# A graph network and LSTM kernel: a pipelined GNN, another order at the end of the tridiagonal stage, and state copies on ScalarE

### What does this kernel compute?

```python
h = relu(layernorm(x))
# layer 1: spectral GNN
deg = sum(A, 0) + sum(A, 1) - diag(A)
L_norm = d_inv_sqrt[:, None] * (diag(deg) - A) * d_inv_sqrt[None, :]
_, U = eigh(L_norm)
agg = einsum('mn,bnd->bmd', U.T, h)
out = relu(agg @ W1 + b1) @ W2 + b2
x = x + einsum('nm,bmd->bnd', U, out)
# layer 2
h = relu(layernorm(x))
h = relu(einsum('ts,bsh->bth', adj, h @ Wg0 + bg0))
h = relu(einsum('ts,bsh->bth', adj, h @ Wg1 + bg1))
for p in range(1, 5):        # windows of p steps
    nw = T // p
    wins = h[:, :nw * p, :].reshape(B * nw, p, H)
    last = lstm_last(Wih[p-1], Whh[p-1], bih[p-1], bhh[p-1], wins)
    h = h.at[:, arange(nw) * p + (p - 1), :].set(last.reshape(B, nw, H))
x = x + h
```

### What does the change do?

- The tail: the last grid rows' dependent pairs of operations alternate on VectorE with the operations that stood ahead of them, and GpSimd's last row count comes after its shifts of rows. Of the 16 comparison blocks (column index against count) six are made on ScalarE with Sign, and are added with weight 0.5 and an offset.
- ScalarE's order: the sum of squares of the weights goes before the first pass's sign counts, the row variances of x after them; the layer norm's factors are formed in row 20 of the second pass instead of row 3.
- The GNN: the stages of the chunks are interleaved on all engines. ScalarE copies the second layer's output; its bias goes into x as U b2, added by GpSimd. Half of the copies of the mixed rows go to ScalarE. There are 8 matmuls on constants where there were 30.
- The first LSTM unit's products for gates I and G, and their activations, are issued ahead of the last two chunks' state product and state.
- The copies of the early states into the output's layout go from GpSimd to ScalarE, after the tanh of steps 1 and 2 of the last LSTM; layouts are walked in time order.

The core of the diff (of the functions that are only rewritten per chunk, the calls are shown):

```diff
-FACTORS_AT = 3
+FACTORS_AT = 20
...
+SIGNED = 6
...
+        def by_time(view):
+            return view.rearrange("p b w -> p w b")
...
-            count_rows(N // COUNT_ROWS - 2, 0)
-            count_rows(N // COUNT_ROWS - 2, 1)
+                if k == MASKS_AT + 4 * LEVELS:
+                    pool.memset(half16, 0.5).then_inc(warm_consts, 1)
+                    pool.memset(offset16, SIGNED / 2.0).then_inc(warm_consts, 1)
...
+            count_rows(N // COUNT_ROWS - 2, 0)
+            count_rows(N // COUNT_ROWS - 2, 1)
...
-            gp.wait_ge(h_ready, PLAN[SKIPS]['units0'] + H_AHEAD)
-            for h in range(2):
-                for part in range(2):
-                    new = last_H[:, h * LSTM_HALF:(h + 1) * LSTM_HALF, part, :].rearrange("p b (w r) -> p b w r", r=SKIPS)
-                    old = Hv[:, :, h, part, :].rearrange("p (w r) b -> p b w r", r=SKIPS)
-                    pool.tensor_copy(new[:, :, :, 0:SKIPS - 1], old[:, :, :, 0:SKIPS - 1]).then_inc(early_states, 1)
+            gp.wait_ge(term_ready, 1)
+            for j in range(GROUP):
+                chunk = rows4(X[:, j * CW:(j + 1) * CW])
+                pool.tensor_tensor(chunk, chunk, b2_term[:, :].unsqueeze(1).to_broadcast([N, CB, N]), ALU.add).then_inc(x_biased, 1)
...
-            row_sums_of_x()
+            row_sums_of_x(0, NB // 2)
+            act.wait_ge(consts, 22)
+            act.wait_ge(grid_above_ready, 1)
+            for i in range(GRID - SIGNED, GRID):
+                A_.activation(grid_above[:, i * N:(i + 1) * N], col_index[:, :], ACT.Sign, bias=neg_counts[:, i:i + 1]).then_inc(grid_signed, 1)
+            row_sums_of_x(NB // 2, NB)
             shift_inner(0)
...
-            row_variances_of_x()
+            weight_squares()
             early_signs_of(0)
             shift_inner(1)
+            row_variances_of_x()
...
-            weight_squares()
             early_signs_of(1)
...
+            act.wait_ge(hidden_psum, 1)
+            A_.copy(b2_term[:, :], bank[7][:, 0:N]).then_inc(term_ready, 1)
+
+            def hidden_layer(j):
+                act.wait_ge(hidden_psum, j + 2)
+                A_.activation(slot_b[j], bank[j][:, :], ACT.Relu, bias=b1_col).then_inc(hidden_ready, 1)
+
+            def output_layer(j):
+                act.wait_ge(mlp_psum, j + 1)
+                A_.copy(slot_a[j], bank[4 + j][:, :]).then_inc(mlp_ready, 1)
+
+            hidden_layer(0)
+            hidden_layer(1)
+            output_layer(0)
+            hidden_layer(2)
+            output_layer(1)
+            hidden_layer(3)
+            output_layer(2)
+            output_layer(3)
+
...
+            normalise(0)
+            normalise(1)
+            mixed_rows(0)
+            act.wait_ge(ln_var_ready, 2)
+            ln_std(NB // 2, NB)
+            act.wait_ge(ln_scales, 6)
+            normalise(2)
+            mixed_rows(1)
...
+            graph_hidden(0)
+            graph_hidden(1)
             A_.activation(sign_tmp[:, 51:52], small[:, 30:31], ACT.Sigmoid)
-
-
-            def gates(z, it, a, s):
+            graph_hidden(2)
+            graph_hidden(3)
+            state(0)
+            state(1)
+
...
+            def early_state(h, part):
+                act.wait_ge(h_ready, PLAN[SKIPS]['units0'] + H_AHEAD)
+                new = last_H[:, h * LSTM_HALF:(h + 1) * LSTM_HALF, part, :].rearrange("p b (w r) -> p w r b", r=SKIPS)
+                old = Hv[:, :, h, part, :].rearrange("p (w r) b -> p w r b", r=SKIPS)
+                A_.copy(new[:, :, 0:SKIPS - 1, :], old[:, :, 0:SKIPS - 1, :]).then_inc(early_states, 1)
...
-
+                        if z == SKIPS and s in (1, 2):
+                            early_state(s - 1, a)
+
+            gates(1, 0, 0, 0, 0, 2)
+            state(2)
+            state(3)
             for it in range(0, ITERS[1]):
-                gates(1, it, 0, 0)
+                gates(1, it, 0, 0, 0 if it > 0 else 2)
...
-            for i in range(GRID):
-                pe.wait_ge(grid_above_ready, i // (GRID // 4) + 1)
-                last = mm(bank[2][:, 0:1], grid_above[:, i * N:(i + 1) * N], ones16[:, :], start=i == 0, stop=i == GRID - 1)
...
+            mm(bank[2][:, 0:1], warm_weights[:, :], offset16, stop=False)
+
+            def add_compared(part):
+                compared = (GRID - SIGNED) // 2
+                pe.wait_ge(grid_above_ready, part + 2)
+                for i in range(part * compared, (part + 1) * compared):
+                    mm(bank[2][:, 0:1], grid_above[:, i * N:(i + 1) * N], ones16[:, :], start=False, stop=False)
+
+            def add_signed(first, end):
+                for i in range(first, end):
+                    pe.wait_ge(grid_signed, i + 1)
+                    at = (GRID - SIGNED + i) * N
+                    last = mm(bank[2][:, 0:1], grid_above[:, at:at + N], half16, start=False, stop=i == SIGNED - 1)
+                return last
+
+            add_compared(0)
+            add_signed(0, SIGNED - 2)
+            add_compared(1)
+            last = add_signed(SIGNED - 2, SIGNED)
             last.then_inc(index_ready, 1)
 
             pe.wait_ge(taus_ready, 1)
...
+            mm(bank[7][:, 0:N], U_T[:, :], b2_row[:, :]).then_inc(hidden_psum, 1)
...
+            hidden_product(0)
+            hidden_product(1)
+            output_product(0)
+            hidden_product(2)
+            output_product(1)
+            back_product(0)
+            back_product(1)
+            hidden_product(3)
+            output_product(2)
+            output_product(3)
+            back_product(2)
+            back_product(3)
+
+            keep_warm(*[CW] * 6, warm_bank=bank[3])
...
+            mix_product(0)
+            mix_product(1)
+            graph_product(0)
+            graph_product(1)
+            mix_product(2)
+            mix_product(3)
+            second_product(0)
+            second_product(1)
+            graph_product(2)
+            graph_product(3)
+            state_product(0)
+            state_product(1)
+            second_product(2)
+            second_product(3)
+
+            def first_gate(gi):
+                m = GATE_BLOCK[gi]
+                mm(unit(bank[gi], 1), gate_weights[:, m * N:(m + 1) * N],
+                   H_times[:, 0:HALF, 0:LSTM_HALF]).then_inc(gate_psum, 1)
+
+            pe.wait_ge(weights_split, 2 + SPLIT // CW)
+            pe.wait_ge(state_ready, 2)
+            first_gate(I_)
+            first_gate(G_)
+            state_product(2)
+            state_product(3)
+            first_gate(O_)
...
+            FIRST, LAST = GRID_ROWS, N - 1
+            EARLY = LAST - 1 - (N - COUNT_ROWS)
+            dve.wait_ge(tail_shifted, 1)
+            tail_pivot(FIRST)
             dve.wait_ge(beta_ready, STEPS)
             D.tensor_scalar(signs[:, 1:STEPS + 1].bitcast(I32), betas[:, 0:STEPS].bitcast(I32), SIGN_BIT, ONE_BITS,
                             ALU.bitwise_and, ALU.bitwise_or).then_inc(tri_ready, 1)
+            tail_recip(FIRST)
+            dve.wait_ge(row_copied, STEPS + 1)
             D.tensor_scalar(betas[:, STEPS:STEPS + 1], x_row[:, N - 1:N], -1.0, None, ALU.mult).then_inc(tri_ready, 1)
...
+            tail_recip(FIRST + 4)
+            flags_done = ops(stt(grid_flags[:, 0:EARLY * GRID], grid_pivots[:, (N - COUNT_ROWS) * GRID:(LAST - 1) * GRID], 0.0,
+                                 grid_flags[:, 0:EARLY * GRID], ALU.is_lt, ALU.add))
+            tail_pivot(LAST - 1)
+            after(flags_done)
+            counts_done = ops(D.tensor_reduce(grid_counts[:, :], grid_flags[:, :].rearrange("p (k s) -> p s k", s=GRID), AX_X, ALU.add))
+            tail_recip(LAST - 1)
+            after(counts_done)
+            row_done = ops(count_row(LAST - 1, grid_counts[:, :]))
+            tail_pivot(LAST)
+            after(row_done)
+            dve.wait_ge(grid_pivot, N)
+            then(count_row(LAST, grid_counts[:, :]))
+            D.tensor_scalar(neg_counts[:, :], grid_counts[:, :], -1.0, 0.5, ALU.mult, ALU.add).then_inc(grid_above_ready, 1)
+            compared = (GRID - SIGNED) // 2
+            for i in range(2):
+                part = slice(i * compared, (i + 1) * compared)
...
+            row_statistics(0)
+            add_residual(1)
+            row_statistics(1)
+            dve.wait_ge(stats_ready, 2)
+            means_done = ln_variance(0, NB // 2)
+            add_residual(2)
+            ln_factors(2, 0, NB // 2, means_done)
+            row_statistics(2)
+            add_residual(3)
+            row_statistics(3)
+            dve.wait_ge(stats_ready, GROUP)
+            means_done = ln_variance(NB // 2, NB)
...
+            first_bias(0)
+            first_bias(1)
+            mixed_rows(2)
+            mixed_rows(3)
+            second_bias(0)
+            second_bias(1)
+            first_bias(2)
+            first_bias(3)
+            second_bias(2)
+            second_bias(3)
...
-                        product = by_batch(product)
```

(177 more changed lines are left out.)

76 lines of the change are left out of this document (20 added, 56 removed).

### What does the profiler show before the change?

How to read it: one execution, slowest core, us unless ns; L and a number is a source line. 1 busy time by engine, 2 the same in 40 slices (tenths; PEclk the granted TensorE clock), 3 DMA queues, 4 the chain that set the end, 5 groups by cost and what they waited for, 6 DMA issues and landing times.

```text
span 533.4 us, 10920 instructions; the slowest of 8 cores (528.7 to 533.4 us)
## 1 busy us (share of the span) xinstructions
PE 444.6 (83%) x2475; PEld 280.7 (53%) x2475; DVE 464.8 (87%) x2972; ACT 370.0 (69%) x1539; POOL 188.3 (35%) x746
## 2 busy tenths in 40 slices
PE   8999999999999999999974831626747999999794
PEld 3555555655666656666644621515314757446482
DVE  5999999999999999999999997996997584788875
ACT  3888888888888898888884268655801246777572
POOL 4246656655556556666673100000004000000400
PEclk9999999999999999999995555656879999999889
DMA  5500000000000000000000000000000000000002
GB/s 116 149 1 2 1 2 1 2 2 1 2 0 3 2 1 2 2 1 2 2 1 2 1 1 1 1 1 2 1 1 1 0 2 1 1 0 1 1 1 80
DMA packets 6105, 5.24 MB, mean 10 GB/s; under 512 B 244, under 2 KB 5016, under 8 KB 6040
## 3 DMA queue, kind: packets, MB, share of 16 engines
q1 hardware_dynamic: 6040, 4.54, 3.3%
HBM read 3.49 MB, written 1.05 MB: 9 GB/s over the span
## 4 chain that ended last, share of the span: by engine, by line
PE 52%; DVE 38%; ACT 6%; issue 3%; POOL 1%; DVEq 0%; POOLq 0%; ACTq 0%
PE bank L873 51%; DVE work L1202 14%; DVE step_cols L1202 3%; DVE work L1356 2%; DVE work L1433 1%; DVE work L1435 1%; DVE work L1492 1%; ACT normal_turned L690 1%; DVE grid_recip L1296 1%; ACT work L851 1%; ACT sign_scratch L714 1%; DVE work L1673 1%; DVE ident_x_odd L1202 1%; DVE work L1671 1%; DVE work L1490 1%
## 5 line engine op out<-in xcount | busy, mean ns | idle before, releaser
L873 PE MATMUL bank<-ones,warm_weights 128*128 128x512 f16 (+1 forms) x608 | 175.7, 379 | 9.5 <-DVE work L1202 7.0
L873 PE MATMUL bank<-work 128*128 128x1 f32 (+46 forms) x672 | 128.7, 294 | 6.2 <-ACT work L726 2.5
L873 PEld LDWEIGHTS bank<-work 128*128 128x128 f32 x672 | 97.9, 195 | 63.8 <-DVE work L1202 50.4
L1202 DVE SCALAR_TENSOR_TENSOR work<-work 128x10 f32<-128x10 f32 (+6 forms) x421 | 89.9, 251 | 11.0 <-ACT work L851 10.5
L873 PEld LDWEIGHTS bank<-ones,warm_weights 128*128 128x128 f16 x608 | 63.3, 122 | 24.5 <-DVE work L1202 8.2
L480 POOL TENSOR_TENSOR work<-work 128x1 f32<-128x1 f32 x126 | 23.9, 190 | 102.2 <-DVE work L1202 102.0
L657 ACT ACTIVATE step_cols<-below,work 128x1 f32<-128x1 f32 x126 | 37.1, 294 | 17.2 <-DVE work L1343 7.6
L662 ACT ACTIVATE step_cols<-bank,ident_tiny,step_cols 128x1 f32<-128x1 f32 x126 | 44.3, 351 | 0.1
L453 POOL TENSOR_SCALAR grid_next_part<-grid_recip,work 128x16 f32<-128x16 f32 x120 | 43.7, 365 | 0.2 <-DVE step_cols L1354 0.2
L668 ACT ACTIVATE normal_turned<-work 128x126 f32<-128x126 f32 (+62 forms) x126 | 42.4, 337 | 0.0
L485 POOL TENSOR_SCALAR late_cols<-work 128x1 f32<-128x1 f32 x126 | 35.6, 282 | 11.6 <-DVE step_cols L1354 3.3
(11 more groups left out here) (368 smaller groups left out, 1061.1 us busy)
## 6 DMA issues: line engine op xcount, KB each, us to landing
X<-in_x_dram SPq DMA_DIRECT2D x2, 512.0 KB, 8.6
out_dram<-X SPq DMA_DIRECT2D x4, 256.0 KB, 3.6
w<-in_L_gnn_W_dram SPq DMA_DIRECT2D x2, 64.0 KB
wg<-in_L_gnn_Wg_dram SPq DMA_DIRECT2D x2, 64.0 KB
adj_s<-in_adj_dram SPq DMA_DIRECT2D x1, 64.0 KB, 1.9
bias_rows<-in_L_gnn_b_dram SPq DMA_DIRECT2D x2, 0.5 KB
bias_rows<-in_L_gnn_bg_dram SPq DMA_DIRECT2D x2, 0.5 KB
bias_rows<-in_L_gnn_bih_dram SPq DMA_DIRECT2D x1, 8.0 KB
```

The source lines that it names most:

```text
L873: return T.matmul(dst, lhsT, rhs, start=kw.get("start", True), stop=kw.get("stop", True))
L1202: return D.scalar_tensor_tensor(dst, in0, scalar, in1, op0, op1)
```

### What were the times without the change?

| what | value |
|---|---|
| time before, median of 3 runs | 534.62 us (534.5 to 535.12) |
| the profiled execution's own time | 535.13 us |
| its span on the slowest core (core 5) | 533.4 us |
| spans of the 8 cores | 528.7 to 533.4 us |
| VectorE busy | 464.8 us (87%) |
| TensorE matmul busy | 444.6 us (83%) |
| ScalarE busy | 370.0 us (69%) |
| GpSimd busy | 188.3 us (35%) |
| chain that ended last, by engine | PE 52%, DVE 38%, ACT 6%, issue 3% |

### What happened to the run time?

Change in run time: +1.0%.

The changed kernel takes 540.16 us (median of 4 runs, 539.53 to 540.66) against 534.56 us (4 runs): a ratio of 1.0105, 95% interval 1.0088 to 1.0123, so 5.6 us slower where 10 us faster was forecast. The profiled execution took 539.53 us; its slowest core, core 6, has a span of 537.7 us (the cores 534.3 to 537.7).

The account below looks back on a forecast made before the run. The prediction took a dependent chain, VectorE in the shift passes and TensorE in the GNN, to bound the kernel. Tail 3, first pass 2, GNN 3.5 and state copies 1.5 sum to 10 us: 525 us, range 520.5 to 529.5.

Parts of the forecast that it names:

- the price of a copy: Last LSTM: each state copy on ScalarE costs some 0.85 us, about 0.6 us shows, 2.5 us for the four.
- The other half of this step: State copies: VectorE operations beside GpSimd's copies take 1.45 us instead of 0.29; about 4 us lost there would be regained.
- The first pass that narrows the eigenvalues: First shift pass: ScalarE's variances go behind the sign counts, squares of about 4 us come ahead; 2 us gained.
- The tail, the last grid rows and the comparisons: Tail: fewer VectorE comparisons save 1.1 us, preparations between dependent grid rows another 1.5 to 2; estimate 3 us.
- the filled gaps: Last grid rows: preparations placed between dependent rows fill gaps and save 1.5 to 2 us.
- the gate products: GNN into the first LSTM: with stages interleaved, the gate products come 3.5 us earlier.
- The feared fall of the clock: GNN: with 8 constant matmuls instead of 30, TensorE's clock falls to 0.50, adding some 12 us, ending near 537 us.
- the 1.5 forecast for moving them: Last LSTM: net gain from moving the four state copies from GpSimd to ScalarE, 1.5 to 2 us, entered as 1.5.

### Why was the prediction wrong?

**The main cause.** The four copies of early states went from GpSimd to ScalarE and were turned to time order, in which neighbouring elements of the output lie 512 bytes apart. A copy of 768 elements a partition then takes 3.6 us, ScalarE's gates for the next unit stand behind it, and four periods of the last LSTM (from one tanh to the next) grow to 5.98 us, where three had been 2.82 and one 3.70. With the copies back on GpSimd the changed kernel took 531.3 us instead of 540.2; with this part alone in the kernel before, that became 1.5% slower (8.1 us); with only the walk turned back to batch order, on the same engine, the changed kernel took 532.4 us. So 7.7 of the 8.9 us are the order, and 1.1 the change of engine.

**The step that failed** was the price of a copy: "on ScalarE each copy costs some 0.85 us", of which 0.6 would show, 2.5 us in all, net a gain of 1.5 to 2. No row stood behind this price; it is what a contiguous operation would take (0.6 us were measured for 512 elements, which scales to some 0.9 for 768), though the diff showed a new order of the axes. By its own terms, 1.92 us of gates, 0.42 of tanh and 0.85 in a cycle of 2.8, 0.4 us would have shown and not 0.6. The copy measured 3.6 us, of which 3.16 showed beyond a period of 2.82, 12.6 us in all. Even in batch order it measured 1.54 us, nearly the 1.65 us that GpSimd needed for one, and 1.33 us showed each time (a period of 4.15 us). The other half of this step held: four VectorE operations that had taken 1.25 to 1.71 us beside GpSimd's copies fell to 0.29 to 0.42, and 4.4 us were gained where 4 were forecast. Not forecast was another 0.9 us: TensorE had run at a granted clock of 0.50 behind that stall, which made one period 3.70 us instead of 2.82. Turning the order of VectorE's last writes was not priced at all; turned back alone it gave 1.8 us.

The Trainium skill, "SBUF — State Buffer", in its section on Door 1, says that accesses which cross to a new 16-byte line each time pay a penalty, so that the stride that is free depends on the type. The traces agree in kind on the output's side: 3.60 against 1.54 us for ScalarE's copy, 0.73 against 0.45 us for VectorE's write, when the elements of the output lie 512 bytes apart. They don't show it for the source: in the copy of 1.54 us it was the source whose elements lay 64 bytes apart, and the copy with a contiguous source was the slower one.

**The first pass that narrows the eigenvalues, forecast at 2 us gained, measured 0.3 lost.** There ScalarE's variances (6.27 us) were to make way for squares of about 4 us; those took 3.77. Missed was the bias operand that the change adds to the sign counts (in a line that the excerpt of the diff above leaves out): 0.37 us instead of 0.28 each, 7.35 us instead of 5.51 in the pass. Missed too was that eight of ScalarE's row sums (2.33 us) came to stand between its comparisons and the shifted diagonals, which so started only 0.8 us earlier and not the tail's 2.2. In the second pass the same sign counts were waited for, and up to the GNN another 1.1 us went, for which the forecast had no term. Without the bias operand alone the changed kernel took 536.5 us, 3.7 us less.

The Trainium skill, "ScalarE: Activation LUTs", in its section "What ACT_TABLE_LOAD costs", gives about 93 ns for each pointer operand of an ACTIVATE. The trace agrees: 369 against 278 ns.

**The tail, the last grid rows and the comparisons, forecast at 3 us, measured 2.2.** VectorE's comparisons gave 1.14 us (3.01 to 1.87) as forecast, the filled gaps about 1 where 1.5 to 2 were forecast.

**The GNN, where the gate products were forecast 3.5 us earlier, gained 3.6.** From its first matmul to TensorE's release by the first LSTM's state it took 49.3 us before and 45.7 after. The first gate product itself came 5.5 us earlier, 28.2 us after the GNN's first matmul instead of 33.7; 1.95 us of that are the state products of the last two chunks, which had stood ahead of it and now run behind it, so they are no gain. GpSimd's four additions to x took 4.96 us and ended at 421.2 us, before VectorE's first addition to x at 421.44, so they met none of its work. The feared fall of the clock did not come: the granted clock was 1.00 from 415 to 461 us with 8 matmuls on constants instead of 30.

In sum, the gains before the copies were 4.4 us where 8.5 were forecast, the end of contention was right, and the copies and final writes cost what made it a loss. The rest of the forecast would have missed without them too. An estimate: the 531.3 us with the copies on GpSimd, less the 1.5 forecast for moving them, are 529.8; only less the 3.7 of the bias operand and the 1.8 of the last writes, if these add up, do they come to 524.3, near the 525 forecast.

### What carries over to other kernels?

A change of the order of axes in an access pattern is a change of cost, not of notation: find the step in bytes between neighbouring elements of the output, and price the operation from a row with the same step, never from a contiguous one scaled by width. Before work is given to an engine inside a dependent recurrence, take its idle time per period from the timeline (here 0.58 us of 2.82) and hold the new operation's whole length against it; work that an idle engine does slowly can be cheaper even when it disturbs a neighbour. Read small additions to a call, such as a bias operand, as costs too, and multiply them by the count where the operations are waited for.

### What did the runs show of the hardware?

- ScalarE copying 128x768 two-byte elements: 1.54 us with neighbours of the output one or two elements apart and those of the source 64 bytes, 3.60 us with the output's 512 bytes apart and the source contiguous by eights. That is 2.0 and 4.7 ns per element; a 512-wide contiguous operation took about 0.6 us.
- VectorE writing 128x256 two-byte elements: 0.29 us contiguous, 0.45 us with a step of four elements (and its source strided), 0.73 us with a step of 512 bytes and a contiguous source. The operation that also reads its first source in the output's step took 0.42, 0.73 and 1.29 us.
- A VectorE operation beside GpSimd's copies takes about as long as a whole copy: 1.23 to 1.71 us instead of 0.29 to 0.42, in both kernels with the copies on GpSimd. The Trainium skill, "SBUF — State Buffer", section "SBUF: two separate sides", calls this an exclusive lock on a pair of ports held for an instruction; the lengths (GpSimd's copies 1.65 us each) agree.
- Behind the first copy on ScalarE TensorE had idled 2.19 us, and its granted clock from 506.4 to 510.1 us was 0.61, between its two levels of 1.2 and 2.4 GHz; twelve matmuls took 2.60 us there and 1.47 us before it. Both kernels with the copies on GpSimd show the same fall behind their own stall (2.77 us for the twelve). There it made one period 3.70 us instead of 2.82; behind ScalarE's copies it cost nothing that shows, as the periods were 5.98 to 6.00 us with it and without it.
